# Graph convolution on TensorE: delta weighed against a turned adjacency matrix, and rows turned as float32r from a copied tile

## What was changed

In bounded layers the exponential takes a bias of zero and doesn't wait for row maxima, and these are left out. The scores are symmetric, so without the maxima the exponentials are too: their squares times those of the turned adjacency matrix, which comes as a further input laid out on the host, are turned delta. GpSimd masks two squares of the turned matrix into an upper and a lower part; VectorE multiplies three pairs of squares from SBUF. TensorE's turns of delta fall away there. The rows of all graphs but a stage's first are copied by DMA from the float32 tile to a float32r tile, and turned from it as float32r. Loads, the statistics of the rows two graphs on and their power take other places in the order.

```diff
             def move_h(b):
+                if b >= total or not of(b).norm:
+                    return
+                sp.wait_ge(h_ready, 2 * b)
+                sp.wait_ge(ht_ready, 2 * b)
+                sp.dma_start(h_r[:].bitcast(F32), h_sb[:]).then_inc(h_moved, 16)
+            def load_adjt(b):
+                if b >= bounded:
+                    return
+                wait(sp, dt_stored, 3 * b)
+                sp.dma_start(adjt_sb[:], rows(adj_t, b % graphs)).then_inc(adjt_loaded, 16)
...
             for b in range(total):
-                if b + 2 < total and of(b + 2).norm:
-                    load_front(b + 2)
+                if b + 1 < total:
+                    load_adj(b + 1)
+                load_adjt(b + 1)
+                if b + 3 < total and of(b + 3).norm:
+                    load_front(b + 3)
...
-                if b + 1 < total:
-                    load_adj(b + 1)
+                move_h(b + 2)
                 if b > 0:
                     store(b - 1)
...
+            def mask_adjt(b):
+                if b >= bounded:
+                    return
+                pool.wait_ge(adjt_loaded, 16 * b + 16)
+                wait(pool, dt_stored, 3 * b)
+                for to, mask in ((adjt_upper, upper), (adjt_lower, lower)):
+                    pool.tensor_tensor(to[:], squares(adjt_sb)[:, 0:4:3], mask[:], ALU.mult).then_inc(adjt_masked, 1)
...
                 split_proj(b, 3)
+                if b + 2 <= total:
+                    pre_power(b + 2)
                 if b > 0:
                     scale_rows(b - 1)
                     shift_rows(b - 1)
-                if b + 2 <= total:
-                    pre_power(b + 2)
                 post_power(b)
+                mask_adjt(b + 1)
...
             def exponentials(b):
-                act.wait_ge(max_steps, 2 * b + 2)
                 wait(act, denom_steps, 2 * b)
+                if of(b).bounded:
+                    act.wait_ge(u_ready, b + 1)
+                else:
+                    act.wait_ge(max_steps, 2 * (b - bounded) + 2)
+                wait(act, dt_stored, 3 * b)
                 for t in range(RT):
-                    nc.scalar.activation(exp_sb[:, t], u_ps[:, t], ACT.Exp, bias=neg_max[:, t:t + 1], scale=scale,
+                    nc.scalar.activation(exp_sb[:, t], u_ps[:, t], ACT.Exp,
+                                         bias=0.0 if of(b).bounded else neg_max[:, t:t + 1], scale=scale,
                                          accum_out=exp_sum[:, t:t + 1]).then_inc(exp_made, 1)
...
             def maxima(b):
+                if of(b).bounded:
+                    return
...
             def store_dt(b):
-                dve.wait_ge(dt_ready, b + 1)
+                if of(b).bounded:
+                    dve.wait_ge(exp_made, 2 * b + 2)
+                    dve.wait_ge(adjt_masked, 2 * b + 2)
+                    wait(dve, dt_split, b)
+                    exp = squares(exp_sb)
+                    nc.vector.tensor_tensor(delta_t[:, 0], exp[:, 0:4:3], adjt_upper[:], ALU.mult).then_inc(dt_stored, 1)
+                    nc.vector.tensor_tensor(delta_t[:, 1], exp[:, 0:4:3], adjt_lower[:], ALU.mult).then_inc(dt_stored, 1)
+                    nc.vector.tensor_tensor(delta_t[:, 2], exp[:, 1:3], squares(adjt_sb)[:, 1:3],
+                                            ALU.mult).then_inc(dt_stored, 1)
+                    return
+                dve.wait_ge(dt_ready, b - bounded + 1)
...
                 for n in range(3, 3 * RT):
+                    if n == 5 and b + 2 <= total:
+                        pre_norm(b + 2)
                     store_proj(b, n)
-                if b + 2 <= total:
-                    pre_norm(b + 2)
...
             def transpose_h(b):
...
+                        if b == 0:
+                            done = nc.tensor.transpose(to, h_sb[:, t, c * P:(c + 1) * P], ident[:])
+                        else:
+                            done = nc.tensor.transpose(to.bitcast(F32R), h_r[:, t, c * P:(c + 1) * P], ident_r[:])
...
             def transpose_delta(b):
+                if of(b).bounded:
+                    return
```

More of the change, by code:

```diff
@@ L48 @@
 UNIT_FOLDS, GRAPH_FOLDS = 3, 5
-Layer = namedtuple("Layer", "index src biases gamma beta residual dst norm")
+Layer = namedtuple("Layer", "index src biases gamma beta residual dst norm bounded")
 def wait(eng, sem, value):
@@ L236, in wait_out_free, with digcn_stage @@
             eng.wait_ge(self.stored[layer], 16 * b)
-def digcn_stage(nc, tag, graphs, layers, adj, weights, handover, following):
+def digcn_stage(nc, tag, graphs, layers, adj, adj_t, weights, handover, following):
     scale = float(D) ** -0.5
@@ L246, in digcn_stage @@
     total = graphs * len(layers)
+    bounded = graphs * sum(layer.bounded for layer in layers)
     def of(b):
@@ L255, in wait_residual, with squares @@
         eng.wait_ge(sems[b % 2], 16 * (b % graphs // 2 + 1))
+    def squares(tensor):
+        return tensor[:].rearrange("p t (s n) -> p (t s) n", n=P)
     def loaded_rows(b):
@@ L276, in digcn_stage @@
         ident = sb("ident", [P, P])
+        ident_r = sb("ident_r", [P, P], F32R)
+        h_r = sb("h_r", [P, RT, D], F32R)
         upper = sb("upper", [P, RT, P])
@@ L287, in digcn_stage @@
         delta = sb("delta", [P, RT, NODES])
+        adjt_sb = sb("adjt", [P, RT, NODES])
+        adjt_upper = sb("adjt_upper", [P, RT, P])
+        adjt_lower = sb("adjt_lower", [P, RT, P])
         diag_junk = sb("diag_junk", [P, RT, P])
@@ L337, in digcn_stage @@
         adj_loaded = sem("adj_loaded")
+        adjt_loaded = sem("adjt_loaded")
+        adjt_masked = sem("adjt_masked")
         res_loaded = [sem(f"res_loaded{n}") for n in range(2)]
@@ L343, in digcn_stage @@
         h_ready = sem("h_ready")
+        h_moved = sem("h_moved")
         h_loaded = sem("h_loaded")
@@ L386, in load_front, with move_h @@
                     sp.wait_ge(ht_ready, 2 * b)
-                    sp.dma_start(h_sb[:], rows(of(b).src, b % graphs)).then_inc(h_loaded, 16)
+                    sp.dma_start(h_r[:].bitcast(F32), rows(of(b).src, b % graphs)).then_inc(h_loaded, 16)
+            def move_h(b):
+                if b >= total or not of(b).norm:
[3 more added lines that the diff above has]
+                sp.dma_start(h_r[:].bitcast(F32), h_sb[:]).then_inc(h_moved, 16)
             def load_adj(b):
@@ L407, in _ @@
                 weights.load(sp, 0)
+            load_adjt(0)
             for k, layer in enumerate(layers):
@@ L418, in _ @@
             load_res(1)
+            load_front(2)
+            move_h(1)
             sp.wait_ge(w_split, mats)
@@ L421, in _ @@
             for b in range(total):
-                if b + 2 < total and of(b + 2).norm:
-                    load_front(b + 2)
-                elif b + 2 == total and following < len(handover.sources):
+                if b + 1 < total:
[3 more added lines that the diff above has]
+                    load_front(b + 3)
+                elif b + 3 == total and following < len(handover.sources):
                     sp.wait_ge(h_ready, 2 * (total - 1))
                     handover.load_rows(sp, following)
-                if b + 1 < total:
-                    load_adj(b + 1)
+                move_h(b + 2)
                 if b > 0:
@@ L502, in _ @@
             pre_power(1)
+            pool.wait_ge(consts_made, n_consts)
+            mask_adjt(0)
             for b in range(total):
@@ L524, in normalise @@
                 if b == total and following < len(handover.sources):
-                    act.wait_ge(ht_ready, 2 * total)
+                    act.wait_ge(h_moved, 16 * (total - 1))
                     handover.normalise(act, following)
@@ L529, in normalise @@
                 act.wait_ge(pre_made, b)
-                wait(act, ht_ready, 2 * b)
+                if b == 1:
+                    act.wait_ge(ht_ready, 2)
+                wait(act, h_moved, 16 * (b - 1))
                 for t in range(RT):
@@ L564, in _ @@
                 handover.normalise(act, 0)
+            act.wait_ge(consts_made, n_consts)
+            nc.scalar.copy(ident_r[:], ident[:]).then_inc(consts_made, 1)
             split_ht(0)
@@ L614, in maxima @@
             def maxima(b):
+                if of(b).bounded:
+                    return
                 dve.wait_ge(u_ready, b + 1)
                 nc.vector.tensor_reduce(row_max[:], u_ps[:], AX, ALU.max).then_inc(max_steps, 1)
-                dve.wait_ge(max_steps, 2 * b + 1)
+                dve.wait_ge(max_steps, 2 * (b - bounded) + 1)
                 nc.vector.tensor_scalar(neg_max[:], row_max[:], -scale, None, ALU.mult).then_inc(max_steps, 1)
@@ L758, in transpose_h @@
                     handover.wait_head(pe, layers[0].index)
+                elif b == 1:
+                    pe.wait_ge(consts_made, n_consts + 1)
+                    pe.wait_ge(h_moved, 16)
                 elif of(b).norm:
-                    pe.wait_ge(h_ready, 2 * b)
```

(24 more changed lines are left out.)

## The computation

```python
h = jnp.maximum(_layernorm(x, axis=-1), 0.0)
x = x + _L0_gnn_ref(h, adj, ...)        # graph convolution, below
...                                      # two attention layers
h = jnp.maximum(_layernorm(x, axis=-1), 0.0)
x = x + _L3_gnn_ref(h, adj, ...)        # the same convolution twice; the first one's output feeds the second

# one graph convolution
u = jnp.einsum('bld,bmd->blm', h, h) / jnp.sqrt(jnp.asarray(d, h.dtype))
p = jax.nn.softmax(u, axis=-1)
delta = p * adjacency
attn = delta / (jnp.sum(delta, axis=2, keepdims=True) + 1e-10)
h_left, h_self, h_right = (h @ W.T + b for W, b in ...)
ctx = (upper(attn) @ h_left + diag(attn)[..., None] * h_self + lower(attn) @ h_right)
return jax.nn.relu(layernorm(ctx) * gamma + beta)
```

## The kernel as it stood

| | us |
|---|---|
| median of three runs | 3120.89 (3118.87 to 3122.04) |
| profiled execution | 3118.07, span 3116.4 |
| TensorE busy, matmuls | 3037.7 (97%) |
| VectorE busy | 2411.0 (77%) |
| ScalarE busy | 1984.4 (64%) |
| GpSimd busy | 1987.7 (64%) |

### One profiled run, no edit

How to read it: one execution, slowest core, us unless ns; L and a number is a source line. 1 busy time by engine, 2 the same in 40 slices (tenths; PEclk the granted TensorE clock), 3 DMA queues, 4 the chain that set the end, 5 groups by cost and what they waited for, 6 DMA issues and landing times. The chain is left out here.

```text
span 3116.4 us, 75437 instructions
## 1 busy us (share of the span) xinstructions
PE 3037.7 (97%) x24768; PEld 2803.5 (90%) x24768; DVE 2411.0 (77%) x8059; ACT 1984.4 (64%) x5779; POOL 1987.7 (64%) x2261
## 2 busy tenths in 40 slices
PE   8999998999999999799999999989999999999998
PEld 8999997788888887688888888879999999999998
DVE  6888887788888887677777777767778777777777
ACT  4444443898988988788888888854444443333333
POOL 5777776334444343577777777757777776666665
PEclk9999999999999999899999999989999999999999
DMA  4222222677777776555555555542222222222222
GB/s 136 94 94 88 86 88 90 227 252 251 251 248 249 253 251 236 195 200 202 206 205 202 207 200 200 202 158 63 69 68 68 69 63 76 88 94 94 93 94 77
DMA packets 303411, 474.29 MB, mean 152 GB/s; under 512 B 24496, under 2 KB 196784, under 8 KB 303024
## 3 DMA queue, kind: packets, MB, share of 16 engines
q1 hardware_dynamic: 303024, 469.47, 44.7%
HBM read 168.17 MB, written 75.50 MB: 78 GB/s over the span
## 5 line engine op out<-in xcount | busy, mean ns | idle before, releaser
L1289 ACT ACTIVATE l_probs<-l_neg_scores,l_neg_max 128x256 f32<-128x256 f32 x1536 | 766.8, 505 | 9.5 <-DVE l_neg_max L1467 5.4
L1467 DVE CUSTOM_DVE_ANT_0 l_neg_scores<-l_s_ps,l_sbias 128x256 f32<-128x256 f32 x1536 | 568.8, 419 | 137.6 <-PE l_s_ps L1668 137.6
L492 POOL TENSOR_TENSOR l_proj_lo<-l_proj,l_proj_hi 128x384 fp32r<-128x384 f32 x384 | 399.7, 1041 | 293.2 <-ACT l_proj_hi L557 293.1
L673 DVE TENSOR_TENSOR l_proj<-l_proj_ps,l_bias 128x384 f32<-128x384 f32 x576 | 319.3, 554 | 209.9 <-PE l_proj_ps L790 206.5
L790 PE MATMUL l_proj_ps<-l_w_hi,l_ht_hi 128*128 128x384 f32 x1728 | 403.5, 341 | 0.0
L790 PE MATMUL l_proj_ps<-l_w_lo,l_ht_hi 128*128 128x384 f32 x1728 | 393.0, 335 | 0.0
L790 PE MATMUL l_proj_ps<-l_w_hi,l_ht_lo 128*128 128x384 f32 x1728 | 392.9, 334 | 0.0
L1680 PEld LDWEIGHTS l_m_ps<-l_ident_r,l_probs_r 128*128 128x128 f32 x3072 | 299.1, 141 | 50.6 <-issue 36.8
L1477 DVE COPY l_probs_t<-l_m_ps 128x512 f32<-128x512 f32 x448 | 301.7, 685 | 55.1 <-PE l_m_ps L1680 50.8
L557 ACT CAST l_proj_hi<-l_proj 128x384 fp32r<-128x384 f32 x384 | 196.3, 511 | 230.9 <-DVE l_proj L673 230.9
L1680 PE MATMUL l_m_ps<-l_ident_r,l_probs_r 128*128 128x128 f32 x3072 | 332.0, 247 | 3.8 <-DMA l_probs_r<-l_probs 3.8
(11 more groups left out here) (149 smaller groups left out, 7526.7 us busy)
## 6 DMA issues: line engine op xcount, KB each, us to landing
l_probs_r<-l_probs SPq DMA_DIRECT2D x768, 256.0 KB, 2.7
graph_adj<-in_adj SPq DMA_DIRECT2D x160, 256.0 KB, 4.4
graph_x<-x SPq DMA_DIRECT2D x96, 384.0 KB, 3.9
x<-graph_out SPq DMA_DIRECT2D x95, 384.0 KB, 3.3
l_res<-x SPq DMA_DIRECT2D x64, 384.0 KB, 4.2
l_h_r<-graph_h SPq DMA_DIRECT2D x62, 384.0 KB, 3.1
graph_x<-in_x SPq DMA_DIRECT2D x32, 384.0 KB, 4.4
l_res<-in_x SPq DMA_DIRECT2D x32, 384.0 KB, 3.8
```

Source lines behind the costliest of these rows:

```text
L492: pool.tensor_tensor(proj_lo[:, m, t], proj[:, m, t], proj_hi[:, m, t].bitcast(F32), ALU.subtract).then_inc(proj_split, 1)
L673: nc.vector.tensor_tensor(proj[:, m, t], proj_ps[n % 2][:, 0:D], bias[:, b // graphs * mats + ORDER[m]], ALU.add).then_inc(proj_stored, 1)
L1289: nc.scalar.activation(probs[u % 2][:, n, t], neg_scores[u % 2][:, n, t], ACT.Exp, bias=neg_max[b % 2][:, head, t:t + 1], scale=-1.0, accu ...
L1467: nc.vector.tensor_tensor_reduce(neg_scores[u % 2][:, n, t], s_ps[n][:, t], sbias[b % 2][:, t], -scale, LARGE, ALU.add, ALU.min, neg_max[b ...
```

## Forecast, written ahead of the run

TensorE was taken to bound the kernel where the change acts: 40 us from turns of delta plus 9 us from float32r turns, 3121 - 49 = 3072 us; about half was counted, 3121 - 25, about 3096 us, range 3060 to 3150.

## Timing with the edit

New time over old: 1.030, so slower.

The changed kernel takes 3214.16 us (median, 3213.51 to 3215.84) against 3121.18 us: slower, a ratio of 1.030 with a 95% interval of 1.0282 to 1.0318, 93 us.

The account below looks back on a forecast made before the run.

Parts of the forecast that it names:

- half of the gain: Whole kernel: about half of the 49 us gain was counted, 3121 - 25, about 3096 us; faster was given 0.60.
- other side: Loop of 64 graphs: a collision like the weighing's adds 0.8 us each, 51 us, TensorE's gain spent waiting: 3172 us; slower 0.28.
- The loop through GpSimd's power and VectorE's stores: GpSimd's power, VectorE's stores, finish and weighing, then the second projection's split: a second loop as long as TensorE's.
- The masks fit GpSimd's idle time: Before GpSimd's first split: two masks a graph, about 0.7 us each, fit idle time but meet the finish and the weighing.
- TensorE loses 0.63 us a graph with the turns of delta: Bounded layers, 64 graphs: four turns of delta, 0.42 us after a 0.21 us wait, fall away, 40 us in all.
- float32r turns save 0.10 us a graph: Turns of the rows on TensorE: six take 0.65 us as float32r against 0.75 as float32; 94 graphs, 9 us.
- The masked products suffer beside GpSimd: VectorE's products replacing evictions of turned delta: operations on two SBUF tensors, which suffer beside GpSimd; no separate size given.

## Review

### Why the prediction was wrong

The forecast was 3096 us, between 3060 and 3150, faster; the kernel took 3214 us. The main cause of the loss: three VectorE operations on 128x2 numbers, which make the scale and the shift of the rows behind the weighted sums (the square times inverse, the scale and the shift), came to run beside longer GpSimd operations and waited for their ends. They grew from 0.16 us each to 0.90, 0.69 and 0.66 us, 1.76 us a graph, while a graph went from 15.93 to 17.70 us in the first stage and from 15.76 to 17.27 us in the last stage's bounded layer; a graph's length is the time from one start of GpSimd's power behind the variance to the next. With the masks left out of all graphs but a stage's first and GpSimd's order put back, all three took 0.16 us, a first-stage graph 16.10 us, and the kernel 3111.7 us, against 3124.7 us for the kernel before on that chip. With only one input of each put into PSUM, and all work kept, they took 0.16 to 0.17 us and the kernel 3164.0 us; there the finish had moved under a mask and taken 0.5 us more.

The step that failed is the price of these meetings. The forecast counted half of the gain, 25 of 49 us, so it let them cost 24 us, and its other side 51 us on top of the whole gain; the changed kernel lies 102 us above the one with the masks left out and the order put back (3214.2 and 3111.7 us).

Step by step:

- *The loop through GpSimd's power and VectorE's stores is as long as TensorE's work.* Right in the first stage, and the reason why such waits were paid there nearly in full. With the masks left out the scale and the shift fell by 1.03 us, and a first-stage graph by the same (17.70 to 16.67 us). In the last stage's bounded layer the loop had some room: the same three waits made a graph 1.51 us longer.
- *The masks fit GpSimd's idle time, but there they meet the finish and the weighing.* This step failed on what they meet. They start right behind GpSimd's power (319.09 us), and so does what that power releases on VectorE: the scale (319.15 us) and the shift. The finish stayed at 0.94 us, the weighing at 1.23. With the masks left out the kernel took 61 us less; they cost that through operations that the prediction had not counted, on two numbers per partition. An operation of 0.16 us waited here 0.5 us for the rest of a mask of 0.74 us, however small it was itself.
- *The new place of GpSimd's power for the rows two graphs on.* The prediction left it out. It put the addition of beta, 1.85 us, where the square times inverse falls, which had run at 0.16 us beside that power. With the old order alone put back into the changed kernel it took 3183.6 us, 31 us less. Power and square in the kernel before:

```profile
303.74 0.71 POOL L461 TENSOR_TENSOR l_pre_rstd<-l_pre_var,l_minus_half 128x2 f32<-128x2 f32 x1
304.17 0.16 DVE L638 TENSOR_TENSOR l_post_sq<-l_post_mv,l_inv 128x2 f32<-128x2 f32 x1
```

- *TensorE loses 0.63 us a graph with the turns of delta, 40 us.* Mis-sized. In the kernel before with the turns left out of 62 graphs, the first stage stayed at 15.93 us a graph, because TensorE then waited 0.67 us for the second projection's store, and the last stage's bounded layer gained 0.42 us: 13 us by these, 16 us measured (3108.9 against 3124.7). The first stage's loop was already full: there GpSimd waited for the variance once in 26 graphs, in the last stage's bounded layer 24 times, 14.0 us together, which is the room that TensorE's gain needed. And where the room was, TensorE waited for the weighing only once, so the 0.21 us of wait in the 0.63 were not there to win. Waits of the kernel before, 2150 to 2550 us:

```profile
POOL l_post_pow L474 <- DVE l_post_var L642: 14.0, 24, 0.9
PEld l_dt_ps L800 <- DVE l_delta_sum L655: 1.4, 1, 1.4
```

- *float32r turns save 0.10 us a graph.* About right where TensorE sets the pace: six loads took 0.67 us instead of 0.75, and in the unbounded layer 0.13 us a graph came back.
- *The masked products suffer beside GpSimd.* Right in kind, small on the path: the first of the three took 1.11 us where the others took 0.41, and one split beside them 1.2 us instead of 1.0. With masks and order out of the way a first-stage graph was still 0.17 us longer than before; how much of that is theirs was not tried.
- *The other side: one collision of 0.8 us in the loop, 3172 us.* The right mechanism at half its size, and with other operations; there were three, 1.76 us.

The Trainium skill, "SBUF — State Buffer", section "SBUF: two separate sides", says of the port pair that VectorE and GpSimd share that the instruction which starts first keeps it to its end and the other is blocked, and counts VectorE operations with two SBUF inputs among those that take it, against GpSimd operations that read SBUF. By that rule the small operations end with GpSimd's; the trace of the changed kernel agrees, 317.94 after 317.92, 319.84 after 319.83 and 320.53 after 320.51 us. Not for every GpSimd operation, though: beside its power of 128x2 numbers, which reads SBUF and is 0.71 us long, the square with two SBUF inputs took 0.16 us, so here the measurement decides.

### What to carry to other kernels

Before work is put into the idle time of GpSimd, list which VectorE operations with two SBUF inputs start in that stretch, however small, and whether they stand on the loop that sets the pace: here each waited 0.5 to 0.74 us, to the end of the GpSimd operation that had begun before it. One with a single SBUF input did so too (below), so a trace is the test. An engine's work is worth taking away only in the stages where the loop that stands beside it has room; measure that by leaving the work out. When such a wait is removed, look at what moves into its place, as the finish did here.

### What was not expected

- A VectorE operation with a single SBUF input, the variance of 128x2, took 0.52 us instead of 0.17 beside the addition of beta and ended with it, at 305.33 against 305.31 us, in the kernel with the other small inputs in PSUM. Why this form waits was not tried.
- The wait goes both ways: in the same kernel a split of GpSimd that began under the lengthened finish took 1.61 us, where others took 1.01.
- GpSimd's powers, 0.7 us for 128x2 numbers, did not lengthen the small VectorE operations that began beside them in the rows looked at, though they read SBUF as well.
- Masks left out and order put back brought 102 us together, and one by one 61 and 31. By the starts of the powers the two add up in the first stage (1.03 and 0.57 us a graph alone, 1.60 together), so the surplus is hardly the other chip's. It lies in the last stage's bounded layer, 1.02 and 0.57 us alone and 2.07 together: there the weighing also fell from 0.82 to 0.42 us in the mean, and the first masked product from 1.11 to 0.51, with other times of start. Which of these shortened the graph was not tried.
